# Gates between the exponentials of odd steps, and the even half of the feed-forward work at the head of its step

**Profile.** One profiled execution on the slowest core, in us unless ns is written; L12 is line 12 of the kernel. 1 busy time (PEld: TensorE's weight loads), 2 busy tenths in 40 slices (PEclk: granted clock), 3 DMA queues, 4 the chain that ended last, 5 costly groups with the idle time before them and its releaser, 6 DMA issues.

```text
span 3524.2 us, 179889 instructions
## 1 busy us (share of the span) xinstructions
PE 3052.8 (87%) x71952; PEld 2488.7 (71%) x71952; DVE 2813.7 (80%) x5988; ACT 2787.9 (79%) x8799; POOL 2256.1 (64%) x2481
## 2 busy tenths in 40 slices
PE   6798888889888888988888888988888888988884
PEld 4577777777777777777777777777777777777763
DVE  4688888888888788888888888878888888888864
ACT  4488888888888888888888888888888888888882
POOL 2376666766666766666766666676666676666651
PEclk9899999999999999999999999999999999999996
DMA  2021111112111112111112111122111111211110
GB/s 84 16 60 48 45 45 45 52 52 71 45 45 45 51 52 65 52 45 45 51 51 65 45 46 47 50 56 61 50 45 45 46 52 52 67 47 45 45 46 24
DMA packets 112922, 175.90 MB, mean 50 GB/s; under 512 B 27280, under 2 KB 33680, under 8 KB 112784
## 3 DMA queue, kind: packets, MB, share of 16 engines
q1 hardware_dynamic: 112784, 174.41, 18.4%
HBM read 21.22 MB, written 2.10 MB: 7 GB/s over the span
## 4 chain that ended last, share of the span: by engine, by line
PE 52%; ACT 37%; issue 8%; DVE 2%; POOL 1%; DMA 0%; DVEq 0%; ACTq 0%; SPq 0%; POOLq 0%
ACT pr L999 18%; PE ps L686 9%; PE pu L697 7%; PE pt L722 7%; PE pu L699 5%; PE pu L698 5%; ACT qT L1008 5%; PE px L782 5%; PE px L805 3%; ACT L999 3%; PE ps L679 3%; ACT L1016 3%; ACT sq L990 3%; PE px L722 3%; ACT gl L1016 2%
## 5 line engine op out<-in xcount | busy, mean ns | idle before, releaser
L999 ACT ACTIVATE pr<-ps,mx 128x64 f32<-128x64 f32 x3072 | 915.6, 331 | 1.4
L581 POOL TENSOR_TENSOR rt<-rt,rn 128x512 f32<-128x512 f32 x768 | 777.4, 1043 | 200.4 <-DVE rn L1197 193.4
L999 ACT ACTIVATION_READ_ACCUMULATOR pr<-ps,mx 128x1 f32 x3072 | 688.1, 224 | 0.0
L571 POOL TENSOR_TENSOR rt<-rt,tmp 128x512 f32<-128x512 f32 x384 | 502.5, 1330 | 154.7 <-DVE tmp L1167 154.7
L1166 DVE TENSOR_TENSOR rt<-pu,tab 128x512 f32<-128x512 f32 x768 | 526.4, 685 | 69.9 <-ACT sq L990 60.8
L990 ACT ACTIVATE sq<-pu 128x512 f32<-128x512 f32 x768 | 458.4, 598 | 118.6 <-PE pu L699 86.6
L697 PE MATMUL pu<-w_hi,x_lo 128*128 128x512 f32 x1152 | 523.9, 455 | 10.7 <-POOL x_lo L508 6.1
L1167 DVE TENSOR_TENSOR tmp<-pu,tab 128x512 f32<-128x512 f32 x768 | 523.1, 681 | 0.0
L558 POOL TENSOR_TENSOR rt<-rt,tmp 128x512 f32<-128x512 f32 x384 | 479.5, 1270 | 48.0 <-DVE tmp L1167 47.6
L1174 DVE TENSOR_REDUCE ss<-sq 128x16 f32<-128x1024 f32 x384 | 465.5, 1212 | 3.0
L698 PE MATMUL pu<-w_lo,x_hi 128*128 128x512 f32 x1152 | 461.3, 400 | 0.0
(11 more groups left out here) (150 smaller groups left out, 7127.9 us busy)
## 6 DMA issues: line engine op xcount, KB each, us to landing
vw<-v SPq DMA_DIRECT2D x768, 64.0 KB, 2.0
vw<-v SPq DMA_DIRECT2D x384, 128.0 KB, 2.3
vwx<-v SPq DMA_DIRECT2D x384, 128.0 KB, 2.4
w_in<-wqkv SPq DMA_DIRECT2D x20, 512.0 KB, 3.8
wo_s<-wo SPq DMA_DIRECT2D x6, 512.0 KB, 3.5
w_s<-w SPq DMA_DIRECT2D x7, 341.0 KB, 4.5
out<-x SPq DMA_DIRECT2D x8, 256.0 KB, 2.3
w_b<-w SPq DMA_DIRECT2D x6, 192.5 KB, 2.3
```

The lines of the kernel that those rows point to most:

```text
L571: pool.tensor_tensor(rt[:, j % 2, c, :], rt[:, j % 2, c, :], tmp[:, c, :], ALU.add).then_inc(rope_done, 1)
L581: pool.tensor_tensor(r, r, per_head(rn[:, j % 2, c, :]), ALU.mult).then_inc(norm_done, 1)
L999: e = act.activation(pr[:, j % 2, c, par, :], ps[:, par, c * SLOTS:(c + 1) * SLOTS], ACT.Exp, bias=mx[:, j % 2, par, c:c + 1], accum_out=r ...
```

**Starting point.**

| What | Number |
|---|---|
| median of the runs | 3518.69 us |
| the profiled execution: its time, its span | 3525.99 us, 3524.2 us |
| busy in the span: PE, DVE, ACT, POOL | 87%, 80%, 79%, 64% |
| chain that ended last, by engine | PE 52%, ACT 37%, issue 8% |
| mean granted TensorE clock | 0.975 |
| exponentials of one call, first at 1700.09, table load after the eighth at 1702.58 | 2.5 us for eight |
| even feed-forward work on TensorE, one pair, 1718.34 to 1720.31 | 1.30 + 0.12 + 0.12 + 0.43 us |
| first score matmuls of the even, odd and next even step in the chain (two copies of `w_hi`, 1.05 us each, lie in this pair) | 1713.42, 1728.61, 1750.73 |

**Computes.**

```python
def attn_layer(x, Wqkv, qs, ksc, Wo):
    q, k, v = jnp.split(x @ Wqkv, 3, -1)
    ...
    q = l2norm(q) * qs
    k = l2norm(k) * ksc
    q = q * cos * scale + rotate_half(q) * sin * scale
    k = k * cos * inv + rotate_half(k) * sin * inv
    out = local_attention(q, k, v)
    ...
    return out @ Wo

def ffn_layer(x, g, bln, W1, b1, W2, b2):
    mu = x.mean(-1, keepdims=True)
    var = ((x - mu) ** 2).mean(-1, keepdims=True)
    xn = (x - mu) / jnp.sqrt(var + 1e-05) * g + bln
    a, gate = jnp.split(xn @ W1 + b1, 2, -1)
    return a * jax.nn.gelu(gate, approximate=False) @ W2 + b2

for i in range(DEPTH):
    x = attn_layer(shift_tokens(x), Wqkv[i], q_scale[i], k_scale[i], Wo[i]) + x
    x = ffn_layer(shift_tokens(x), ln_g[i], ln_b[i], W1[i], b1[i], W2[i], b2[i]) + x
```

**Modification.** On ScalarE, the odd step makes four of the eight exponentials of its first call, then the three gates, then the fifth exponential, then the evacuation of the keys and the squares, and then the remaining three exponentials ahead of the second call. On TensorE, the even step's feed-forward work goes from behind the first projections to the head of the step, where it waits for `on_done` of the step before in place of `pt_evac`; the transposes of the probabilities in the same step then wait for `xc_done` in place of `on_done`, and `apply` for `resid_done` in place of `xc_done`. On VectorE the even step's feed-forward work goes to the head of the step, ahead of the maxima. The work itself is the same.

```diff
--- before.py
+++ after.py
@@ -734,9 +734,11 @@
                 apart(pe)
                 transpose_halves(pt, lambda i, rows: rt[rows, j % 2, cs[0] + i // 4, i % 4 * P:(i % 4 + 1) * P], tr_done)
 
-            def turn_probabilities(j, t, part):
+            def turn_probabilities(j, t, part, after_parts):
                 pe.wait_ge(exp_done, t * 2 + 2)
-                if part != "first":
+                if after_parts is not None:
+                    pe.wait_ge(*after_parts)
+                elif part != "first":
                     pe.wait_ge(on_done, t)
                 apart(pe)
                 transpose_halves(px, lambda i, rows: pr[rows, j % 2, i, :, :].rearrange("p a s -> p (a s)"), pt_done)
@@ -826,9 +828,9 @@
             def ffn_step(even, f, pos, t, has, fed):
 
                 centre, norm, feed = fed
-                if (norm or feed or centre) and has[3]:
-                    pe.wait_ge(pt_evac, t - 2)
                 if even:
+                    if has[4]:
+                        pe.wait_ge(on_done, t - 3)
                     if feed:
                         down(f - 2)
                     if norm:
@@ -839,10 +841,14 @@
                         mean(pos)
                 else:
                     if norm:
+                        if has[3]:
+                            pe.wait_ge(pt_evac, t - 2)
                         if has[4]:
                             pe.wait_ge(ot_evac, t - 3)
                         up(f - 1)
                     if centre:
+                        if has[3] and not norm:
+                            pe.wait_ge(pt_evac, t - 2)
                         variance(f)
 
             def attention_step(part, j, t, i, start, fed):
@@ -851,21 +857,24 @@
                 pair = i + (j % 2 - 3) // 2
                 f = i - 3
                 pos = (((i + (2 * B - 3)) >> 1) & (B - 1)) * SKEW + ((i + 1) & 1) * PART
+                even = j % 2 == 0
+                up_read = None if even or not fed[1] else f * FC - 1
+                if even and fed[0]:
+                    ffn_step(True, f, pos, t, has, fed)
                 if has[2]:
                     score(at[2], t - 2, part, start, LOW)
                 if has[4]:
                     turn_output(t - 4, has[2])
                 if has[3]:
-                    turn_probabilities(at[3], t - 3, part)
+                    turn_probabilities(at[3], t - 3, part, (xc_done, f + 1) if even and fed[0] else None)
                 if has[2]:
                     score(at[2], t - 2, part, start, HIGH)
                 if has[0]:
                     pe.wait_ge(x_split, t + 1)
                     project(j, t, part, (0, 1))
-                even = j % 2 == 0
-                up_read = None if even or not fed[1] else f * FC - 1
-                after = None if not fed[0] else (xc_done, f + 1) if even else (lvar_read, f + 1)
-                ffn_step(even, f, pos, t, has, fed)
+                after = (lvar_read, f + 1) if fed[0] and not even else None
+                if not even:
+                    ffn_step(False, f, pos, t, has, fed)
                 if has[4]:
                     project_output(at[4], t - 4, has[3])
                 early = part == "first" and j == 1
@@ -992,13 +1001,15 @@
             def values(j):
                 act.activation(v[:, j % 2, :, :], pu[:, :, :], ACT.Copy).then_inc(v_evac, 1)
 
-            def exponents(j, t, par):
-
-                act.wait_ge(max_done, t * 2 + par + 1)
-                for c in range(PAIRS):
+            def exponents(j, t, par, heads=range(PAIRS)):
+
+                if heads[0] == 0:
+                    act.wait_ge(max_done, t * 2 + par + 1)
+                for c in heads:
                     e = act.activation(pr[:, j % 2, c, par, :], ps[:, par, c * SLOTS:(c + 1) * SLOTS], ACT.Exp,
                                        bias=mx[:, j % 2, par, c:c + 1], accum_out=rs[:, j % 2, c, par:par + 1])
-                e.then_inc(exp_done, 1)
+                if heads[-1] == PAIRS - 1:
+                    e.then_inc(exp_done, 1)
 
             def turned(j, t, cs):
 
@@ -1047,11 +1058,14 @@
                 if role == "last" and j == 3:
                     round_weights((g >> 3) + 1, 0)
                 early = part == "first" and j == 1
+                gated = not even and fed[1]
                 if has[2]:
-                    exponents(at[2], t - 2, 0)
-                if not even and fed[1]:
+                    exponents(at[2], t - 2, 0, range(4) if gated else range(PAIRS))
+                if gated:
                     for c in range(FC):
                         gate(f, c)
+                if gated and has[2]:
+                    exponents(at[2], t - 2, 0, range(4, 5))
                 if early:
                     square(j, t, part, (2, 3))
                 if has[1]:
@@ -1064,6 +1078,8 @@
                     round_up(g >> 3)
                 if even and fed[1]:
                     round_normed(f)
+                if gated and has[2]:
+                    exponents(at[2], t - 2, 0, range(5, PAIRS))
                 if has[2]:
                     exponents(at[2], t - 2, 1)
                 if has[1]:
@@ -1295,17 +1311,22 @@
                 even, h = j % 2 == 0, j // 2
                 f = g * 2 + h - 3
                 centre_at, feed_at = positions(g, h)
+                if even:
+                    ffn_head(True, f, g, h, feed_at, fed)
+                    ffn_tail(True, f, centre_at, fed)
                 if has[2]:
                     maxima(at[2], t - 2)
                 if has[0]:
                     if j == 0:
                         dve.wait_ge(tab_ready, (g >> 3) * 4 + 2)
                     rotate(j, t, part, (0, 1))
-                ffn_head(even, f, g, h, feed_at, fed)
+                if not even:
+                    ffn_head(False, f, g, h, feed_at, fed)
                 if has[4]:
                     dve.wait_ge(wo_done, t - 3)
                     add_stream(px[:, 0, :], sequence(g, 1) + j * P, P, resid_done)
-                ffn_tail(even, f, centre_at, fed)
+                if not even:
+                    ffn_tail(False, f, centre_at, fed)
                 if has[0]:
                     sum_squares(j, t, part, 0)
                     if j == 0:
```

**After the run.** Run time went up by 0.69%.

The kernel became slower: 3541.52 us median (3538.14 to 3547.27, four runs) against 3517.42 us for the kernel before (3513.98 to 3523.04, four runs, one more than above), a ratio of 1.0069 with a 95% interval of 1.0049 to 1.0089. The profiled execution has a span of 3541.8 us, 17.6 us more than before.

A forecast was written before the change was run, and what follows sets the result against it. The odd step's path was taken to go through ScalarE's gates. A gain of 96 x 1.1 = 106 us at most (3413 us), less about a tenth for VectorE's longer chain, gave 3424 us, range 3388 to 3480.

The forecast's parts named there:

- The gates come 1.2 us sooner, and the reload of the exponential table fills ScalarE's idle time: Odd step, ScalarE: four exponentials behind the gates save 4 x 0.3 us; reload and fifth exponential (1.28 + 0.3) fill 1.22 idle.
- The queries come 1.1 us sooner in each pair: Odd step: key evacuation about 0.7 us sooner, then reload gone and three exponentials added (0.4); queries evacuated about 1.1 sooner.
- TensorE's 2.0 us of moved work lies where it otherwise waits for the queries: Even step: about 2.0 us of TensorE's work moves to where it otherwise waits for the queries' evacuation.
- The transposes of the probabilities come 1.4 us later: Even step: they wait for VectorE, ready near 1716.9 against 1715.46, holding back scores, projections and squares by about 1.4 us.
- The even step is even, as ScalarE's later idle time of 1.43 us pays for the delay: Even step: ScalarE's 1.43 us idle before the keys, for TensorE work now moved, offsets about 1.4 us; zero gained.
- The strongest way to end slower: Late transposes cost their full 1.4 us, TensorE's moved work gives nothing back: 0.3 us lost per pair, 3547 us.

**Why the prediction was wrong.**

I forecast 3424 us, faster by 2.7%; the kernel became slower by 0.7%. The main cause: TensorE has one queue, and the change put a wait for VectorE into it, at the transposes of the probabilities in even steps. VectorE reaches that point last, behind its longest unbroken run of work, so that TensorE stood still for 150.1 us over 90 steps, and the scores that needed nothing from VectorE stood behind the wait. With the feed-forward move left out and the gates kept, the kernel took 3375.13 us (ratio 0.9575 to the kernel before); with the move alone it took 3616.06 us (1.0262). With the whole change, but those scores put ahead of the wait, it took 3436.35 us (0.9745 against 1.0069 for the change as it is).

Times below are counted from VectorE's first gated product of an odd step. A pair runs from there to the next such product, and a plain pair is one without work on the next weights.

- *The gates come 1.2 us sooner, and the reload of the exponential table fills ScalarE's idle time.* Right. From the odd step's first scores to the gated product it took 9.96 us before and 8.76 with the gates alone, and the idle time of 1.22 us ahead of the keys is gone.
- *The queries come 1.1 us sooner in each pair.* Right in mechanism, too small: the pair fell by 1.56 us (34.06 to 32.50) with the gates alone. Missed was that the two squares behind the keys, no longer held up by TensorE's projection, took 0.95 us instead of 1.29. That is 0.34 of the missing 0.46 us.
- *TensorE's 2.0 us of moved work lies where it otherwise waits for the queries.* This held only in part. The work waits for VectorE to normalise the output of the step before, at 7.6 us, and ends at 9.8. With the gates sooner, the queries are there so early that the scores could start at 8.56. The move delays them by 1.26 us.
- *The transposes of the probabilities come 1.4 us later.* Mis-sized: 2.2 us later than before (12.99 against 10.78), and 2.56 later than with the gates alone, which is what the move has to be measured against. Of the 2.56, 1.26 is the later start of the scores ahead of them, and 1.30 comes from the wait. I took their old start as 1715.46 us, where the chain enters them, and they had started at 1715.29. And I had VectorE ready at 12.4 us, by its old durations. It was ready at 12.8 or 13.4: its rotation waits 0.48 us for squares that now stand behind the reload, and in every second pair its hardware loop starts again (0.67 us), which had been hidden in its idle time before the maxima.
- *The even step is even, as ScalarE's later idle time of 1.43 us pays for the delay.* This is the step that failed. About 1.5 us did come back (2.56 us late at the transposes, 1.01 at the keys), but the debt was larger than the credit. Even a pair in which nothing else goes wrong loses 0.88 us of the gates' 1.56, where I had put nothing. With the second half of the scores ahead of the wait such a pair took 32.63 us instead of 33.38, so 0.75 of the 0.88 us lay in the order of TensorE's queue.
- *Not in the prediction: TensorE's clock.* In 25 plain pairs the idle 1.7 us were followed by a fall of the granted clock (means of 0.58 and 0.53 in the pair read out), and the pair took about 35.3 instead of 33.9 us. Filling the wait with ten useless matmuls took the ratio from 1.0069 to 0.9955. The Trainium skill, in "TensorE: Matmul & The Clock Gate", section "What's actually happening", calls the gate's activity monitor the reason and gives two levels, 1.2 and 2.4 GHz; by that rule idle time can cost twice, once as wait and once behind it. The trace agrees with the levels and the second cost, which was 1.4 us here.
- *Not in the prediction: the weight pairs.* Where GpSimd splits weights and makes tables, VectorE's small Newton operations last up to 2.29 us instead of 0.18. They did so with the gates alone too, and one such pair took 34.75 us there, 2.2 above a plain one. With the move, TensorE's queue waits for exactly these operations, and the same pair took 38.56 us, 5.2 above a plain one of 33.4 us. In the kernel before it took 37.55 us, so that the gates' gain in this pair was lost, and 1.0 us more.
- *The strongest way to end slower* was put at 3547 us, by the late transposes costing 1.4 us with nothing given back. The time came out near that by luck, as it was made of other terms: more delay, most of it given back, and then the clock and the weight pairs. I gave slower one chance in ten, and my sum added the two halves. They do not add: 0.9575 and 1.0262 multiply to 0.983, and the whole was 1.0069. The marks say why, though no run tested it by itself. In the old order the gates bring the even step's first scores forward, from 8.91 to 8.56 us; behind the moved work they put them back, from 9.43 with the move alone to 9.82, because the path there runs through VectorE, whose rotation waits behind the reload.

**What to carry to other kernels.**

Before work is moved into an engine's idle time, follow what the moved wait holds back in that engine's queue: a wait for an engine that is in the middle of its longest run belongs behind everything in the queue that doesn't need it. Here the kernel with the same moved work took 3.2% less when the second half of the scores went ahead of the wait. Measure each half of a two-part change by itself; here one half cost more than the other gained once both were in, and hid a gain of 4.25%. Idle time that is "paid back later" should be added up against the kernel with the other half in it, not against the kernel before.

**What the hardware showed.**

- After 1.70 us without a matmul, behind a stretch at the full clock, TensorE came back at a mean granted clock of 0.58 and 0.53. In the kernel after, 34 plain pairs have a wait of 1.69 to 1.81 us at this place. The clock fell in 25 of them and stayed at 1.00 in 9, among these the longest wait, and waits of 1.69 us are on both sides. Whether the clock falls was thus not decided by the length of the wait alone. What decides it stays open; that keeping TensorE busy there prevents it is shown, as with ten matmuls in the wait it fell in none of the plain pairs.
- A VectorE operation on 32 elements a partition took 2.29 us beside a GpSimd subtraction of 2.37 us, and 0.66 us beside GpSimd's table products. No run took GpSimd's work away, so that the two contend is read from their times only. The 2.29 us stand in the traces of the whole change and of the gates alone; in the kernel before, the longest of these operations took 1.89 us. It cost most where TensorE waited for it.
- A switch of ScalarE's table between Gelu and the exponential cost 1.30 us from start of the load to start of the next function.
